# Attends of two steps run together in every second step of a multi-head attention loop

## Chip, cores and metric

The kernel runs on one core of a Trainium2 chip. The metric is the device time of one execution in microseconds; the time before is the median of three runs.

## What is computed

The reference chains four layers on x of 8 x 256 x 32 x 32: two multi-head attention layers (group norm, 8 heads of 32 channels, residual), one single-head attention layer, and a whitening and colouring layer. The change touches the two multi-head layers only. Cut to what matters, each of them is

```python
h = _group_norm(xf, gn_gamma, gn_beta)
q, k, v = jnp.split(einsum('oc,bcn->bon', w_qkv, h) + b_qkv, 3, axis=1)
sim = einsum('bhdi,bhdj->bhij', q, k) * scale        # 1024 x 1024 for each head
out = einsum('bhij,bhdj->bhid', softmax(sim), v)
x = x + einsum('oc,bcn->bon', w_out, out) + b_out
```

## The kernel before

Names of engines: PE is TensorE, DVE VectorE, ACT ScalarE, POOL GpSimd, SP SyncE. `multi_head_layers` works in 16 units (2 layers x 8 images): 15 in a hardware loop, the last one written out behind it. A unit has two groups `s` of 4 heads, and a group 16 steps: a quarter of the queries (256) against a pair of key blocks, so steps 4q to 4q+3 are one quarter. The engines follow fixed orders and are tied by semaphores alone; nothing is planned at run time.

One step on PE (the loop `unit`, L780 to 820, in this order):

- `burst` (L687): four matmuls, one for each head, of the group to come, into `quad_ps`, four PSUM banks. It first waits until DVE's `reduce_burst` (L843) has read the burst before (`quad_free`). The maxima of 16 bursts make the row maximum of a group.
- `scores` for heads 0 and 1 (L698), two matmuls each, into the next bank of `ring_ps`. The ring has three banks, so each tile waits until the tile three places earlier was read.
- `attend_before` (L726) for the step two before (`LAG`): 8 products of probabilities and values and 4 of pair sums, float32, into `avs_ps` (L716, L721). It waits for POOL's addition (`add_done`).
- `scores` for heads 2 and 3.
- the item of this step, if it has one: a tile in the ring for other work. V projects values (L667 to 669), Q and K project queries and keys for the next unit (L655 to 657), O is the output projection of the image before (L678 to 680), T transposes row maxima (L685), G sums group statistics. `ITEM_AT` and `OUT_AT` give the steps: V at 2 and 3, O at 5 to 8 (group 0 only), G at 6 (group 1 only), Q at 9 and 10, K at 11 and 12, T at 13, in both groups where not said otherwise. The quarter's `avs_ps` is whole after the attend in step 4q+1 of the next quarter.

DVE in each step: `reduce_burst`; in steps 1, 5, 9 and 13 `invert` (L877: transpose, reciprocal, transpose back of the sums, behind ACT's copy `take_avs`); group statistics; then what the step's item needs: `high` and `low` (L864, L870) for Q and K, `add_residual` (L888) for O, the row operation `maxima_as_rows` (L856) for T. ACT: four `exponentials` (L511), between them in some steps `take_avs` (L529, behind head 1's, steps 1, 5, 9, 13), `high_part` (L534), `norm` (L542, group 0, steps 4 to 7) and `take_v` (L522). POOL: `add_pair` (L432) of a step's probabilities into one of two `pair_sum` buffers, then `divide`, `low_part`, `split_h` (L422, which the first Q item waits for) and the coefficients of the norm. SP issues the stacks of queries and keys.

Of the kernel before, what the change touches and what calls it, by code (L numbers as in the profile page):

```python
# [14 lines left out]
F32 = mybir.dt.float32  # L15
F16 = mybir.dt.float16
I32 = mybir.dt.int32
ALU = mybir.AluOpType
# [3 lines left out]
P = 128  # L22
B = 8
# [112 lines left out]
RING = 3  # L136

ITEM_AT = {2: ("V", 0), 3: ("V", 1), 9: ("Q", 0), 10: ("Q", 1), 11: ("K", 0), 12: ("K", 1), 13: ("T", 0)}
OUT_AT = {5: ("O", 0), 6: ("O", 1), 7: ("O", 2), 8: ("O", 3)}
# [4 lines left out]
SPLIT_AT = {6: 0, 8: 1}  # L144
# [16 lines left out]
def item_at(s, step, last):  # L161

    if step in ITEM_AT:
        kind = ITEM_AT[step][0]
        if last and (kind in "QK" or s == 1):
            return None
        return ITEM_AT[step]
    if s == 0:
        return OUT_AT.get(step)
    return ("G", 0) if step == STATS_ITEM and not last else None  # L170


def ring_entries(last):

    out = []
    for s in range(NG):
        for step in range(STEPS):
            out += [(s, step, g, "S") for g in range(HG)]
            item = item_at(s, step, last)
            if item:  # L180
                out.append((s, step, HG, item[0]))
    return out
# [70 lines left out]
def multi_head_layers(nc, t, x_in, w_in, vec_in):  # L253

    X, vec, eps, gmat, ident = t["X"], t["vec"], t["eps"], t["gmat"], t["ident"]
    with ExitStack() as ctx:
        def sb(name, shape, dt):
            return ctx.enter_context(nc.sbuf_tensor(name, shape, dt))
# [15 lines left out]
        h_full = sb("h_full", [P, CB, N], F32)  # L274
# [4 lines left out]
        pair_sum = [sb(f"pair_sum{i}", [P, HG, QUARTER], F32) for i in range(2)]  # L279
# [4 lines left out]
        inv_sum = sb("inv_sum", [P, QUARTER], F32)  # L284
# [136 lines left out]
        def _(pool):  # L421
            def split_h(n, k):  # L422
                pool.wait_ge(h_made, n * CB + (k + 1))
                nc.gpsimd.tensor_tensor(h_part[1][:, k, :], h_full[:, k, :], h_part[0][:, k, :], ALU.subtract).then_inc(h_split, 1)  # L424
# [7 lines left out]
            def add_pair(u, s, step):  # L432

                pool.wait_ge(act_free, act_count(u, s, step, HG - 1))
                pool.wait_ge(step_done, step_count(u, s, step - 2))
                probs_of = probs[step % 4]
                nc.gpsimd.tensor_tensor(pair_sum[step % 2][:], probs_of[:, :, 0:QUARTER], probs_of[:, :, QUARTER:2 * QUARTER],  # L437
                                        ALU.add).then_inc(add_done, 1)

            def divide(z, parity):  # L440

                pool.wait_ge(inv_made, z)
                nc.gpsimd.tensor_tensor(avs_sb[parity][:, 0:QUARTER], avs_sb[parity][:, 0:QUARTER], inv_sum[:],
                                        ALU.mult).then_inc(att_made, 1)
# [18 lines left out]
            nc.gpsimd.memset(pair_sum[0][:], 1.0).then_inc(add_done, 1)  # L463
            nc.gpsimd.memset(pair_sum[1][:], 1.0).then_inc(add_done, 1)
# [40 lines left out]
        def _(act):  # L505
# [30 lines left out]
            def norm_ready(n, k, part):  # L536

                act.wait_ge(gn["link"], (n + 1) * CHAIN_LINKS)
                if part == 1:
                    act.wait_ge(h_split, (n - 1) * CB + (k + 1))  # L540

            def norm(b, n, k, part):  # L542

                scale, bias = gn["small"][:, 4, k:k + 1], gn["small"][:, 5, k:k + 1]
                if part == 0:
                    nc.scalar.activation(h_part[0][:, k, :], X[:, b, k, :], ACT.Identity, scale=scale, bias=bias)
                    return
                nc.scalar.activation(h_full[:, k, :], X[:, b, k, :], ACT.Identity, scale=scale,
                                     bias=bias).then_inc(h_made, 1)
# [4 lines left out]
            for k in range(CB):  # L554
                for part in range(2):
                    norm(0, 0, k, part)
# [13 lines left out]

            def unit(u):
                last = is_last(u)
                for s in range(NG):
                    for step in range(STEPS):
                        quarter = step // KEY_PAIRS - 1
                        exponentials(u, s, step, 0)
                        if step % 4 == 3:
                            if s == 0 and quarter == 0:

                                act.wait_ge(ring_full, ring_index(u, 0, 6, HG) + 1)  # L580
                            if s == 0 and quarter == 2:

                                act.wait_ge(ring_full, ring_index(u, 0, 8, HG) + 1)
                            high_part(quarter_count(u, s, quarter), quarter % 2, s if quarter >= 0 else 1 - s,
                                      quarter % QUARTERS)
                        exponentials(u, s, step, 1)
                        if step % 4 == 1:
                            take_avs(step_count(u, s, step - LAG), quarter_count(u, s, quarter), quarter % 2)
                        exponentials(u, s, step, 2)
                        if s == 0 and step in NORM_AT and not last:  # L590
                            norm_ready(u + 1, *NORM_AT[step])
                            if step == min(NORM_AT):
                                act.wait_ge(ring_full, ring_index(u, 0, 3, HG) + 1)
                        exponentials(u, s, step, 3)
                        if s == 0 and step in NORM_AT and not last:
                            norm((u + 1) % B, u + 1, *NORM_AT[step])
                        item = item_at(s, step, last)
                        if not item:
                            continue
                        kind, i = item  # L600
                        bank, count = bank_of(s, step, HG, last), ring_index(u, s, step, HG) + 1
                        if kind == "V":
                            take_v(bank, count, 1 - s, i)
# [8 lines left out]
        def _(pe):  # L612
# [97 lines left out]
            def attend(s, step):  # L710
# [9 lines left out]
                for g in range(HG):  # L720
                    last = nc.tensor.matmul(avs_ps[g * D:(g + 1) * D, QUARTER:2 * QUARTER], ones[:],  # L721
                                            pair_sum[step % 2][:, g, :], start=False, stop=(pair == KEY_PAIRS - 1),
                                            skip_group_check=True)
                last.then_inc(step_done, 1)

            def attend_before(u, s, step):  # L726

                s, step = (s, step - LAG) if step >= LAG else (s - 1, step + STEPS - LAG)
                pe.wait_ge(add_done, step_count(u, s, step) - 3)
                if step % KEY_PAIRS == 0:  # L730

                    pe.wait_ge(avs_taken, quarter_count(u, s, step // KEY_PAIRS - 1))
                attend(s % NG, step)
# [37 lines left out]
            for g in range(HG):  # L771
# [3 lines left out]
                last = nc.tensor.matmul(avs_ps[at, QUARTER:2 * QUARTER], ones[:], pair_sum[0][:, g, :], start=False,  # L775
# [3 lines left out]

            def unit(u):  # L780
                last = is_last(u)
                after, layer_out = (u + 1) % MHA_UNITS // B, (u + B - 1) // (2 * B)
                for s in range(NG):
# [3 lines left out]
                    for step in range(STEPS):  # L787
# [11 lines left out]
                        attend_before(u, s, step)  # L799
                        scores(u, s, step, 2)  # L800
                        scores(u, s, step, 3)
                        item = item_at(s, step, last)
                        if not item:
                            continue
                        kind, i = item
                        if kind == "Q" and i == 0 and s == 0:
                            pe.wait_ge(h_split, u * CB + 2 * CB)
                        if kind == "O":
                            pe.wait_ge(att_low, quarter_count(u, 0, -1) + 2 * (i // CB))
                        out = wait_bank(u, s, step, HG)  # L810
                        if kind == "V":
                            project_v(out, u // B if s == 0 else after, 1 - s, i)
                        elif kind in "QK":
                            project(out, after, (WQ if kind == "Q" else WK) + s * P, i)
                        elif kind == "O":
                            project_out(out, layer_out, i)
                        elif kind == "T":
                            transpose_max(out, u * NG + (s + 1))
                        else:
                            group_stats(out, u + 2)  # L820
# [3 lines left out]
            for step in range(LAG):  # L824
                attend_before(MHA_UNITS, 0, step)
# [8 lines left out]
        def _(dve):  # L834
# [42 lines left out]
            def invert(z, parity):  # L877
# [7 lines left out]
                nc.vector.transpose(inv_sum[:].rearrange("p (i r) -> p i r", r=32),  # L885
# [1091 lines left out]
```

## Time and profile before

| | |
|---|---|
| median of 3 runs | 2887.4 us (2886.56 to 2888.55) |
| profiled execution | 2891.79 us, its span 2890.1 us, granted TensorE clock 0.964 |
| PE busy | 2571.9 us (89%) |
| DVE busy | 1989.6 us (69%) |
| POOL busy | 1726.3 us (60%) |
| ACT busy | 1630.0 us (56%) |

Busy is the time with an instruction running, over the whole span; the multi-head layers end at about 2075 us and the other two layers take the rest. Matmul ends are modelled by the profiler, so in a timeline the distance from start to start tells more than a duration. A timeline row merges like instructions that follow each other; the bracket at its end is the idle time before the row and what ended it.

### The profile page before, as it was taken

The numbers are of one execution on the slowest core, as the hardware profiler recorded it, in microseconds if no ns is written. First come the engines' busy times: TensorE is split into PE (matmuls) and PEld (weight loads), VectorE is DVE, ScalarE is ACT, GpSimd is POOL, SyncE is SP. The second block draws the span as 40 slices with busy tenths as digits, with TensorE's granted clock in tenths as the row PEclk, the third lists the DMA queues.
The fourth block names the chain that finished last, engine by engine and source line by source line (L and its number), as shares of the span: only waits on it lengthen the run. The fifth ranks groups of instructions, "written<-read, shape, count | busy, mean of one in ns | idle before, by whom it ended". The sixth has DMA issues, their size and how long they took to land. (4 is left out here: it accounts for less than half of the span.)

```text
span 2890.1 us, 69049 instructions
## 1 busy us (share of the span) xinstructions
PE 2571.9 (89%) x25218; PEld 1347.3 (47%) x25218; DVE 1989.6 (69%) x2310; ACT 1630.0 (56%) x2890; POOL 1726.3 (60%) x1148
## 2 busy tenths in 40 slices
PE   3699999999999999999999899999889988996989
PEld 1244444444444444444444444444334444442986
DVE  5787877878787787877878778787155555553344
ACT  1366666666666666666666666666535555544202
POOL 3377777777777777777777677777733233322230
PEclk8799999999999999999999999999999999998999
DMA  4011111010111101111011111101013333334432
GB/s 167 23 24 24 32 28 34 24 24 23 24 42 28 24 23 24 28 27 39 23 24 24 24 38 26 30 24 38 1 30 70 62 65 65 63 62 86 110 89 116
DMA packets 211832, 125.31 MB, mean 43 GB/s; under 512 B 149696, under 2 KB 182464, under 8 KB 211136
## 3 DMA queue, kind: packets, MB, share of 16 engines
q1 hardware_dynamic: 211520, 120.94, 17.7%
q8 instruction: 222, 3.64, 0.5%
q14 instruction: 90, 0.74, 0.1%
HBM read 28.33 MB, written 8.39 MB: 13 GB/s over the span
## 5 line engine op out<-in xcount | busy, mean ns | idle before, releaser
L437 POOL TENSOR_TENSOR pair_sum<-probs 128x1024 f32<-128x1024 f32 x512 | 1212.4, 2368 | 556.3 <-ACT probs L511 556.3
L511 ACT ACTIVATE probs<-ring_ps 128x512 f32<-128x512 f32 x2048 | 1112.1, 600 | 604.1 <-PE ring_ps L704 599.7
L849 DVE TENSOR_REDUCE part_max<-quad_ps 128x4 f32<-128x2048 f32 x512 | 1169.6, 2284 | 229.3 <-PE quad_ps L694 224.5
L704 PE MATMUL ring_ps<-q_stack,k_stack 97*128 97x256 f16 x4096 | 643.7, 278 | 7.7 <-ACT probs L511 5.9
L716 PE MATMUL avs_ps<-probs,v_keys 128*32 128x256 f32 x8224 | 561.5, 391 | 2.2 <-POOL pair_sum L437 2.2
L704 PEld LDWEIGHTS ring_ps<-q_stack,k_stack 97*128 97x128 f16 x4096 | 306.6, 98 | 390.8 <-issue 222.3
L1191 POOL TENSOR_TENSOR prob_part<-prob,prob_part 128x1024 f16<-128x1024 f32 x64 | 136.2, 2127 | 361.9 <-ACT prob_part L1245 361.9
L694 PE MATMUL quad_ps<-k_high,q_high 32*128 32x512 f16 x2048 | 209.3, 399 | 132.9 <-DVE part_max L849 91.9
L721 PE MATMUL avs_ps<-pair_sum,ones 128*32 128x256 f32 x4112 | 320.5, 384 | 0.0
L716 PEld LDWEIGHTS avs_ps<-probs,v_keys 128*32 128x32 f32 x8224 | 216.8, 110 | 205.6 <-issue 103.8
L1329 PE MATMUL s_ps<-ks,qs 128*128 128x512 f16 x768 | 184.5, 392 | 22.3 <-DVE qs L1384 22.2
L694 PEld LDWEIGHTS quad_ps<-k_high,q_high 32*128 32x128 f16 x2048 | 51.9, 91 | 284.5 <-DVE part_max L849 187.9
L721 PEld LDWEIGHTS avs_ps<-pair_sum,ones 128*32 128x32 f32 x4112 | 135.3, 112 | 92.0 <-issue 6.0
L1238 ACT ACTIVATE prob<-prob,s_inv_sum 128x1024 f32<-128x1024 f32 x64 | 73.5, 1149 | 140.5 <-DVE s_inv_sum L1468 140.5
L1233 ACT ACTIVATE prob<-s_ps,s_neg_max 128x1024 f32<-128x1024 f32 x64 | 71.3, 1114 | 116.3 <-DVE s_neg_max L1460 116.3
L655 PE MATMUL ring_ps<-shared,W 128*128 128x512 f16 x256 | 100.2, 391 | 35.3 <-POOL shared L424 35.3
L1329 PEld LDWEIGHTS s_ps<-ks,qs 128*128 128x128 f16 x768 | 76.4, 101 | 117.6 <-issue 29.3
L1295 PE MATMUL item_ps<-probT,vs 128*128 128x512 f16 x272 | 104.7, 385 | 16.3 <-DMA probT<-prob_part 16.3
L881 DVE STREAM_TRANSPOSE turned_sum<-avs_sb 128x256 f32<-128x256 f32 x129 | 56.9, 441 | 89.3 <-ACT avs_sb L529 89.3
L529 ACT COPY avs_sb<-avs_ps 128x512 f32<-128x512 f32 x129 | 75.9, 589 | 66.1 <-PE avs_ps L721 66.1
L1391 DVE SCALAR_TENSOR_TENSOR X<-item_ps,X 128x512 f32 (+1 forms) x34 | 23.5, 692 | 123.1 <-PE item_ps L1297 123.1
L1296 PE MATMUL item_ps<-probT,vs 128*128 128x512 f16 x272 | 104.4, 384 | 0.0
(244 smaller groups left out, 3457.2 us busy)
## 6 DMA issues: line engine op xcount, KB each, us to landing
q_stack<-q_high SPq DMA_DIRECT2D x256, 64.0 KB, 2.0
k_stack<-k_high SPq DMA_DIRECT2D x256, 64.0 KB, 2.0
style<-style_in SPq DMA_DIRECT2D x16, 1024.0 KB, 10.0
X<-x_in SPq DMA_DIRECT2D x8, 1024.0 KB, 15.5
q_stack<-q_low SPq DMA_DIRECT2D x128, 64.0 KB, 2.0
k_stack<-k_low SPq DMA_DIRECT2D x128, 64.0 KB, 2.0
out<-X SPq DMA_DIRECT2D x8, 1024.0 KB, 4.0
probs<-w_in SPq DMA_DIRECT2D x2, 1024.0 KB, 8.6
```

The lines of the kernel that those rows point to most:

```text
L437: nc.gpsimd.tensor_tensor(pair_sum[step % 2][:], probs_of[:, :, 0:QUARTER], probs_of[:, :, QUARTER:2 * QUARTER], ALU.add).then_inc(add_don ...
L511: nc.scalar.activation(probs[step % 4][:, g, :], bank_of(s, step, g, is_last(u)), ACT.Exp, scale=HEAD_SCALE).then_inc(act_free, 1)
L655: nc.tensor.matmul(out, w1, h_part[0][:, k, at], start=(k == 0), stop=False)
L694: last = nc.tensor.matmul(quad_ps[:, g, :], q_high[s][at, i * P:(i + 1) * P], k_high[s][at, half * HALF:(half + 1) * HALF], start=True, st ...
L704: last = nc.tensor.matmul(out[:, kb * QUARTER:(kb + 1) * QUARTER], k_stack[s][0:MAX_ROW + 1, g, j * P:(j + 1) * P], q_stack[s][0:MAX_ROW + ...
L716: nc.tensor.matmul(avs_ps[at, 0:QUARTER], v_keys[s][:, 2 * pair + kb, at], probs[step % 4][:, g, kb * QUARTER:(kb + 1) * QUARTER], start=( ...
L721: last = nc.tensor.matmul(avs_ps[g * D:(g + 1) * D, QUARTER:2 * QUARTER], ones[:], pair_sum[step % 2][:, g, :], start=False, stop=(pair == ...
L849: nc.vector.reduce_max(part_max[:, :, i, half], quad_ps[:], AX.X).then_inc(quad_free, 1)
L1191: nc.gpsimd.tensor_tensor(prob_part[i % 2][1][:], prob[i % 2][:], prob_part[i % 2][0][:], ALU.subtract).then_inc(prob_low, 1)
L1295: nc.tensor.matmul(out, v1, p1, start=(jb == 0), stop=False)
L1296: nc.tensor.matmul(out, v1, p2, start=False, stop=False)
L1329: last = nc.tensor.matmul(s_ps[i % 2][:, half, :], q_part[e][qx][:, k, at], k_part[e][kx][:, k, half * HALF:(half + 1) * HALF], start=(k = ...
```

## The change

The attends of a pair of steps run one behind the other in the odd step, where there were one in each. In even steps the item moves to where the attend was, between the score tiles of heads 1 and 2, and the ring's order with it. Items are spread anew: O goes to steps 5, 6, 8 and 14 of group 0; in group 1, Q goes to 7 and 9, K to 10 and 12. There are four `pair_sum` buffers, so an addition waits for the attend four steps before instead of two. To make room, `h_full` holds one channel half (its second use waits for the split of the first) and the inverse goes into the unused half of `avs_sb` in place of `inv_sum`. The splits of `h` on POOL come at steps 5 and 8 where they came at 6 and 8. The number of instructions of each kind does not change.

```diff
-ITEM_AT = {2: ("V", 0), 3: ("V", 1), 9: ("Q", 0), 10: ("Q", 1), 11: ("K", 0), 12: ("K", 1), 13: ("T", 0)}
-OUT_AT = {5: ("O", 0), 6: ("O", 1), 7: ("O", 2), 8: ("O", 3)}
+PAIR_SUMS = 4
+
+ITEM_AT = (
+    {2: ("V", 0), 3: ("V", 1), 5: ("O", 0), 6: ("O", 1), 8: ("O", 2), 14: ("O", 3),
+     9: ("Q", 0), 10: ("Q", 1), 11: ("K", 0), 12: ("K", 1), 13: ("T", 0)},
+    {2: ("V", 0), 3: ("V", 1), 6: ("G", 0), 7: ("Q", 0), 9: ("Q", 1), 10: ("K", 0), 12: ("K", 1), 13: ("T", 0)},
+)
...
-SPLIT_AT = {6: 0, 8: 1}
+SPLIT_AT = {5: 0, 8: 1}
...
+def item_before(step):
+
+    return step % 2 == 0
...
-            out += [(s, step, g, "S") for g in range(HG)]
+            tiles = [(s, step, g, "S") for g in range(HG)]
             item = item_at(s, step, last)
             if item:
-                out.append((s, step, HG, item[0]))
+                tiles.insert(2 if item_before(step) else HG, (s, step, HG, item[0]))
+            out += tiles
...
-        h_full = sb("h_full", [P, CB, N], F32)
+        h_full = sb("h_full", [P, N], F32)
...
-                pool.wait_ge(step_done, step_count(u, s, step - 2))
+                pool.wait_ge(step_done, step_count(u, s, step - PAIR_SUMS))
...
                 if part == 1:
-                    act.wait_ge(h_split, (n - 1) * CB + (k + 1))
+                    act.wait_ge(h_split, n * CB + k)
...
                         exponentials(u, s, step, 1)
+                        if item_before(step):
+                            take_item(u, s, step)
...
-                if step % KEY_PAIRS == 0:
+                if (step - 1) % KEY_PAIRS == 0:
 
                     pe.wait_ge(avs_taken, quarter_count(u, s, step // KEY_PAIRS - 1))
+                attend(s % NG, step - 1)
                 attend(s % NG, step)
...
                         for g in range(2):
                             scores(u, s, step, g)
-                        attend_before(u, s, step)
-                        scores(u, s, step, 2)
-                        scores(u, s, step, 3)
...
+                        if item_before(step):
+                            emit_item(u, s, step)
                         else:
-                            group_stats(out, u + 2)
+                            attend_before(u, s, step)
+                        for g in range(2, HG):
+                            scores(u, s, step, g)
+                        if not item_before(step):
+                            emit_item(u, s, step)
```

## Rows read from the trace of the kernel before

**Rows 1.** Busy time by stretch: start:end, length, busy of each engine, clock, DMA.

```profile
1000.00:1200.00 200.00, 187.76 (x2179) 93.67 (x2172) 163.09 (x149) 135.20 (x253) 153.13 (x96) 1.00 0.11 26
```

**Rows 2.** List of waits: engine, line, releaser, us in total, times, longest.

```profile
PE quad_ps L694 <- DVE part_max L849: 91.9, 90, 5.5
```

**Rows 3.** Timeline, step without item: start, us, engine, line, output<-input, count.

```profile
1044.85 0.40 PE L694 MATMUL quad_ps<-k_high,q_high 32*128 32x512 f16 x4
...
1045.71 1.07 PE L716 MATMUL avs_ps<-probs,v_keys 128*32 128x256 f32 x16
...
1047.15 0.61 PE L704 MATMUL ring_ps<-q_stack,k_stack 97*128 97x256 f16 x4
...
1047.69 0.40 PE L694 MATMUL quad_ps<-k_high,q_high 32*128 32x512 f16 x4
```

**Rows 4.** Timeline of PE: a Q or K item, and a V item (24 rows).

```profile
1028.35 0.61 PE L704 MATMUL ring_ps<-q_stack,k_stack 97*128 97x256 f16 x4
1028.79 0.38 PE L655 MATMUL ring_ps<-shared,W 128*128 128x512 f16 x1
...
1030.18 0.40 PE L694 MATMUL quad_ps<-k_high,q_high 32*128 32x512 f16 x4
...
1057.66 0.22 PE L667 MATMUL ring_ps<-W,shared 128*128 x1
...
1059.10 0.39 PE L694 MATMUL quad_ps<-k_high,q_high 32*128 32x512 f16 x4
```

**Rows 5.** Timeline: a reduce, the burst that waited for it, its reduce.

```profile
1096.02 2.26 DVE L849 TENSOR_REDUCE part_max<-quad_ps 128x4 f32<-128x2048 f32 x1
...
1098.34 0.40 PE L694 MATMUL quad_ps<-k_high,q_high 32*128 32x512 f16 x4 [0.52 <-DVE part_max L849]
...
1098.78 2.29 DVE L849 TENSOR_REDUCE part_max<-quad_ps 128x4 f32<-128x2048 f32 x1 [0.51 <-PE quad_ps L694]
```

**Rows 6.** Timeline: reduces behind other DVE work (K, O, inverse), and T's.

```profile
1031.08 0.75 DVE L874 SCALAR_TENSOR_TENSOR k_low<-ring_ps,qk_bias,k_high 128x512 f16<-128x512 f32 x1
1031.74 2.28 DVE L849 TENSOR_REDUCE part_max<-quad_ps 128x4 f32<-128x2048 f32 x1
...
1007.64 0.40 PE L694 MATMUL quad_ps<-k_high,q_high 32*128 32x512 f16 x4
...
1008.58 2.28 DVE L849 TENSOR_REDUCE part_max<-quad_ps 128x4 f32<-128x2048 f32 x1
...
1109.14 0.61 PE L704 MATMUL ring_ps<-q_stack,k_stack 97*128 97x256 f16 x4
...
1111.06 2.25 DVE L849 TENSOR_REDUCE part_max<-quad_ps 128x4 f32<-128x2048 f32 x1
...
1095.84 0.24 DVE L861 TENSOR_SCALAR neg_max<-ring_ps 32x128 f16<-32x128 f32 x1
```

**Rows 7.** Timeline: exponentials, an addition, a norm, a split.

```profile
1047.58 2.06 ACT L511 ACTIVATE probs<-ring_ps 128x512 f32<-128x512 f32 x4 [0.78 <-PE ring_ps L704]
1048.82 2.37 POOL L437 TENSOR_TENSOR pair_sum<-probs 128x1024 f32<-128x1024 f32 x1 [0.48 <-ACT probs L511]
...
1011.34 1.24 ACT L548 ACTIVATE h_full<-X,gn_small 128x1024 f32 x1
...
1018.08 2.13 POOL L424 TENSOR_TENSOR shared<-h_full,shared 128x1024 f16<-128x1024 f32 x1
```

**Rows 8.** Timeline of PE: first bursts of two units, and a second burst.

```profile
980.07 0.61 PE L694 MATMUL quad_ps<-k_high,q_high 32*128 32x512 f16 x4 [3.02 <-DMA q_stack<-q_high]
...
984.48 0.40 PE L694 MATMUL quad_ps<-k_high,q_high 32*128 32x512 f16 x4
...
1103.99 0.40 PE L694 MATMUL quad_ps<-k_high,q_high 32*128 32x512 f16 x4 [2.75 <-DMA q_stack<-q_high]
```

**Rows 9.** Timeline of PE: attends of the last unit, second half (no bursts).

```profile
2059.53 1.07 PE L716 MATMUL avs_ps<-probs,v_keys 128*32 128x256 f32 x16
...
2062.37 1.07 PE L716 MATMUL avs_ps<-probs,v_keys 128*32 128x256 f32 x16
```

## Prediction before the change was run

> **What bounds the kernel now.** I read first the busy time by stretch, then the list of waits, then the timeline of single steps. In a stretch of the multi-head layers TensorE is busy 188 of 200 us at full clock, VectorE 163, GpSimd 153, ScalarE 135 [rows 1]. TensorE is the bound; among its waits the largest is that of the burst (the four maximum matmuls into `quad_ps`) for VectorE's reduce of the burst before, 91.9 us in 90 places [rows 2]. The timeline gives the parts of a step without an item [rows 3]: burst to attend 0.86, attend 1.44, two score tiles 0.54 (so burst to first tile 0.32); some 2.85 us from burst to burst. Two tiles with an item behind them take 0.44 [rows 4], so about 0.11 is lost wherever the array changes from one tile shape to another; a step has four such changes. A Q, K or O item adds 1.39 up to the next burst (1.28 of matmuls and a change), a V item 1.44 [rows 4].
>
> VectorE is hardly behind. `quad_ps` is one buffer: the reduce starts 0.44 after its burst, takes 2.26 to 2.29, and the next burst follows 0.06 later [rows 5]. So two bursts are never closer than 2.78. Today each step has 2.85 us of TensorE work between bursts, and the turn fits with 0.07 to spare.
>
> **What the change does to a step pair.** The burst stays at the head of every step, and VectorE's order (reduce, then the inverse, then the item) stays too. The attends of two steps go into the odd step. Take a pair's time as G (even burst to odd burst) + W (what the first odd tile waits beyond its 0.33) + H (the odd burst to the next even one, without W).
>
> H: 0.33 + 0.54 + two attends 2.73 (2 x 1.33 and one change of 0.11 behind them, of which one is saved) + 0.54 = 4.14; with a Q, K or O item 0.45 + 1.39 in place of the last 0.54, 5.44; V 5.49; T about 4.40.
>
> Gain: a pair has six changes of shape for eight. By the rows 2 x 0.11 x 256 pairs = 54 us at most. The page TensorEngine Tiling (Key Properties) of the Trainium skill says that a change of tiling mode drains the array; the 0.11 agrees with it, and a kernel that felt this rule alone would take the time of rival (a).
>
> Loss 1, the turn of the burst. In the even step the attend is gone, so without an item TensorE has 0.33 + 0.98 = 1.31 us of work until the next burst, and G is 2.78 all the same. With a Q, K, V or O item it has 2.6 and the turn still decides. The surplus of TensorE work in the odd step can't be lent to the even one, as each engine runs in order. A pair without items takes 2.78 + 4.14 = 6.92 for 5.69.
>
> Loss 2, VectorE starts the even reduce late. Behind an odd Q or K item its high and low parts stand ahead of the reduce, which starts 1.56 after the burst [rows 6]: G = 1.56 + 2.28 + 0.06, say 3.91. Behind an odd O item 0.94: G = 3.28. Behind the step that takes a quarter's sums (steps 1, 5, 9, 13) with no item the inverse stands ahead; the reduce starts 1.92 after the first tile behind the attends [rows 6], which is 1.38 after the even burst: G = 3.72. After step 13 the row operation (0.24, [rows 6]) comes too: G about 3.68. Before, 2.85 or 4.14 us of TensorE work hid these.
>
> Loss 3, the even item's bank. The item now stands third of five in a ring of three, so the first odd tile waits until it is read. VectorE reads Q, K and O items only behind the reduce of their step, Q and K for 1.47 (0.75 twice, [rows 6]), O for one pass of the same size, taken as 0.75: W = 1.08 for Q or K, 0.41 for O. V is read by ScalarE in time.
>
> ScalarE and GpSimd: four exponentials back to back take 2.06, the first starting 0.43 after its tile, and an addition takes 2.37 [rows 3, 7]. In a pair without items the odd step's last exponential ends 1.01 after the even burst, the addition about 3.45, and the attends start at 2.78 + 0.87 = 3.65: covered with 0.15 to 0.2 to spare. If that cover goes, attends wait for the addition, and what is queued behind them on TensorE (tiles, item, burst) waits too. Deeper buffers (four pair sums) thus remove a wait that was not the late one. In steps 4 to 7 normalisation (1.24 each, [rows 7]) makes ScalarE late once: step 8's tiles come through at 3.73 instead of 2.78. The split for Q in step 9 starts behind step 8's addition, ends at about 9.0 and still holds Q back 1.5 us (2.13 long, [rows 7]). DMAs on SP are neither added nor moved past work that they wait for; their issue follows ScalarE's count as before. Smaller `h_full` and the inverse in `avs_sb` add a wait for the first split, done by 5.3 in pair 6-7 when its normalisation runs at 8.8: nothing.
>
> **The sum**, pair by pair, steps 0-1 to 14-15. Group 0: 6.92, 9.21, 8.23, 7.83, 10.70, 10.43, 9.39, 8.24 = 70.95; before, burst to burst, these are 5.70, 8.63, 7.54, 8.28, 10.12, 8.28, 8.38, 6.28 = 63.21. Group 1: 6.92, 9.21, 6.92, 9.17, 9.36, 9.13, 8.26, 7.82 = 66.79, before 56.33. (The two halves and the unit are seen in three bursts: 980.07 and 1103.99 in [rows 8], 1044.85 in [rows 3]; 123.92 is 63.21 + 56.33 + 2.75 and a slow first step of 1.56.) Example, 10-11 of group 0 (Q even, K odd): 3.91 + 1.08 + 5.44 = 10.43. A unit is thus 18.2 us longer; 15 looped units make 273. The wait at the loop's turn (2.75, [rows 8]) stays. The last unit has no bursts in its second half; there attend to attend is 2.84 a step [rows 9], and a pair becomes the chain two tiles, exponential of the last (1.55), addition (2.47), attends (2.73) = 6.75 for 5.68: some 8 us over its eight pairs, 7 in its first half, 1 at its end: 16. Together 289. The profiled execution is 2890.1 span and 1.7 around it, 2891.8; its median is 4.4 lower. 2887.4 + 289 = 3176.
>
> Unknown costs: the saved change, between 0 and 0.11 each (the nearest row is the 0.11, which I take; without it +54). Losses 2 and 3, with normalisation and split, carry about 260 of the 289: if VectorE were always ready the unit would be 16 x 6.92 + 9.8 for odd items = 120.5, only 1 us over before. If the additions come 0.3 late in each pair, +75.
>
> **The rivals.** (a) The drains count and nothing else: 2887.4 - 54 = 2833. It is the case in which the even step's wait is hidden, and it decides as soon as the burst's turn fits the even step's work, that is, if a reduce took under about 0.8 us or burst and reduce had a second buffer. The 2.28 of every reduce and the 0.06 behind it speak against it [rows 5]. 3%.
> (b) Only the turn counts, VectorE's late starts being absorbed elsewhere: 15 x 1 + 10 for the last unit, 2912; with half of losses 2 and 3 about 3045. For it: VectorE's sum of work is under TensorE's. Against it: each of those starts is seen in the rows, and ring and reduce order are fixed. 14%.
> (c) The clock falls in the new waits. After the 3.02 us wait at a unit's turn the first step took 4.41 instead of 2.85 us, after the 2.75 us one it did not [rows 8]; so 1.56 is the price of one fall. Waits here come to 2.4 us in pieces in pairs 10-11 and 12-13. If four such places a unit each cost 1.56, 15 x 4 x 1.56 = 94: 3270. 14%. The page TensorE: Matmul & The Clock Gate (Why this matters for your kernels) of the Trainium skill warns that idle gaps between bursts of matmuls bring the clock down; the two rows show one case that agrees and one that doesn't.
> (d) No change: gains and losses within 6 us of each other. It needs (b) with no loss at all. 2%.
>
> **How the numbers follow.** 67% for the forecast, 3080 to 3235. The range takes in half of (c) and the late additions: 3070 to 3275; below it lie (a), (d) and the lower half of (b). Chances: faster by over 0.2% (what a measurement of this kernel can tell) 3%, within it 2%, slower 95%.
>
> **What would show it.** In the profile after: TensorE's wait at the burst for VectorE's reduce grows from 92 us to some 200 to 300; score tiles wait for the reads of Q, K and O; the burst-to-burst distance from even to odd is 2.8 in pairs without items and 3.9 behind Q and K; two attends run without a gap in about 2.7. The reduce stays at 2.28. Wrong would be: even steps of 1.3 us, odd tiles that do not wait for an even item, or a granted clock under 0.95 in these layers.

## The result, and the profile after

The changed kernel takes 3279.7 us (median of 4 runs, 3273.9 to 3285.0) for 2888.0 of the kernel before in the same series: a ratio of 1.1355, 95% interval 1.1338 to 1.1372. It is 391.7 us slower, where the forecast said 289, and lies 4.7 us above the upper end of the range, 3275. The profiled execution has a span of 3280.6 us and a mean granted clock of 0.928 (0.964 before).

Busy time by stretch of the kernel after, columns as in [rows 1]:

```profile
1000.00:1200.00 200.00, 169.20 (x1771) 82.62 (x1772) 128.99 (x115) 110.32 (x205) 124.61 (x79) 0.91 0.11 25
```

TensorE is busy 169 us of 200 where [rows 1] had 188, and the clock is 0.91 for 1.00. Every engine has less to do per microsecond: nothing became the bound by its amount of work. The list of waits, columns as in [rows 2]:

```profile
PE quad_ps L703 <- DVE part_max L867: 184.4, 223, 5.3
...
PE ring_ps L713 <- DVE k_low L892: 46.2, 45, 1.1
...
PE ring_ps L713 <- DVE q_low L892: 27.2, 30, 1.1
```

The burst's wait for the reduce doubles against [rows 2], and tiles wait for VectorE to read the even item, as Loss 3 said. The costliest groups (line, engine, operation, tile, shape, count | busy, mean ns of one | idle before, releaser):

```profile
L867 DVE TENSOR_REDUCE part_max<-quad_ps 128x4 f32<-128x2048 f32 x512 | 1169.2, 2284 | 346.3 <-PE quad_ps L703 342.6
...
L725 PE MATMUL avs_ps<-probs,v_keys 128*32 128x256 f32 x8224 | 638.4, 435 | 8.4 <-POOL pair_sum L443 8.4
```

The row of the attends in the kernel before:

```profile
L716 PE MATMUL avs_ps<-probs,v_keys 128*32 128x256 f32 x8224 | 561.5, 391 | 2.2 <-POOL pair_sum L437 2.2
```

The reduce has kept its 2284 ns. The same 8224 matmuls of the attend take 435 ns each where the kernel before has 391; the timeline below shows why: a part of them ran at half clock. Attends wait 8.4 us for additions in the whole execution (2.2 before), so the cover of 0.15 to 0.2 us held nearly everywhere.

Two pairs from the timeline of TensorE (columns as in [rows 3]). First steps 4 and 5 of group 0, with an O item at the end:

```profile
868.92 0.40 PE L703 MATMUL quad_ps<-k_high,q_high 32*128 32x512 f16 x4
...
871.72 0.40 PE L703 MATMUL quad_ps<-k_high,q_high 32*128 32x512 f16 x4 [0.99 <-DVE part_max L867]
872.05 0.61 PE L713 MATMUL ring_ps<-q_stack,k_stack 97*128 97x256 f16 x4
872.59 1.07 PE L725 MATMUL avs_ps<-probs,v_keys 128*32 128x256 f32 x16
...
873.91 1.05 PE L725 MATMUL avs_ps<-probs,v_keys 128*32 128x256 f32 x16
...
875.32 0.61 PE L713 MATMUL ring_ps<-q_stack,k_stack 97*128 97x256 f16 x4
...
948.03 0.40 PE L703 MATMUL quad_ps<-k_high,q_high 32*128 32x512 f16 x4
...
949.32 0.61 PE L654 MATMUL ring_ps<-gstat,gmat 128*128 128x12 f32 x4 [0.17 <-ACT probs L517]
...
951.63 0.61 PE L703 MATMUL quad_ps<-k_high,q_high 32*128 32x512 f16 x4 [1.01 <-DVE part_max L867]
...
953.14 1.94 PE L725 MATMUL avs_ps<-probs,v_keys 128*32 128x256 f32 x16
...
955.70 1.93 PE L725 MATMUL avs_ps<-probs,v_keys 128*32 128x256 f32 x16
...
958.11 0.61 PE L713 MATMUL ring_ps<-q_stack,k_stack 97*128 97x256 f16 x4
...
959.95 0.39 PE L703 MATMUL quad_ps<-k_high,q_high 32*128 32x512 f16 x4
```

The first pair goes as forecast: 2.80 from even to odd burst with 0.99 of waiting, two attends in 2.73 (872.59 to 875.32). The second, steps 6 and 7 of group 1 (from 948.03), has the same two attends in 4.97 (953.14 to 958.11), 1.94 us for 1.07 in each set of 16. The clock shows why, in two stretches of that pair (columns as in [rows 1]):

```profile
948.00:953.10 5.10, 3.84 (x25) 1.54 (x24) 4.16 (x6) 3.54 (x8) 3.75 (x3) 0.78 0.01 3
953.10:958.10 5.00, 5.00 (x49) 2.18 (x48) 1.49 (x1) 1.11 (x3) 2.21 (x2) 0.54 0.00 0
```

In the thin even step TensorE gives out 25 matmuls in 5.1 us; then, while it is busy for 5.00 of 5.00, the granted clock is 0.54, near the lower of its two levels (1.2 of 2.4 GHz). No single wait in that even step was longer than 1.01 us. Such a place, where the clock goes down and the next matmuls take about twice as long, is called a fall below.

Pair by pair, each distance from even burst to even burst, in the unit from 849.93 to 1000.24 of the kernel after, beside the forecast's sums and, for later, a unit of the run e4 (818.29 to 958.03), one of the two of 13 there in which 0-1 of group 0 did not fall:

| pair | g0: forecast | after | e4 | g1: forecast | after | e4 |
|---|---|---|---|---|---|---|
| 0-1 | 6.92 | **9.78** | 6.93 | 6.92 | **8.57** | 6.94 |
| 2-3 | 9.21 | 9.21 | 9.20 | 9.21 | 9.10 | 9.09 |
| 4-5 | 8.23 | 8.24 | 8.23 | 6.92 | 6.94 | 6.94 |
| 6-7 | 7.83 | 7.93 | 7.94 | 9.17 | **11.92** | 9.05 |
| 8-9 | 10.70 | 10.46 | 10.46 | 9.36 | **10.97** | 9.34 |
| 10-11 | 10.43 | 10.46 | 10.46 | 9.13 | 9.15 | 9.15 |
| 12-13 | 9.39 | 9.27 | 9.27 | 8.26 | 8.17 | 8.17 |
| 14-15 | 8.24 | 8.14 | 8.14 | 7.82 + 2.75 turn | **12.00** | 10.43 |

Eleven of sixteen pairs are within 0.25 us of the forecast. The five in bold are not, and in each an attend ran at half clock. One of them, 0-1 of group 0, comes right behind the loop's turn, where the kernel before falls too: over its units this pair takes 7.53 on average and 5.70 without a fall.

### The profile page after: what moved, and what is told of

The parts are those of the page before. It is cut to its first block and busy times, and to the rows that moved or that the text cites. A ratio compares the mean times of both kernels' runs of the same rounds, so it can differ in the third digit from the quotient of the medians.

```text
span 3280.6 us, 68914 instructions
## 1 busy us (share of the span) xinstructions
PE 2709.0 (83%) x25218; PEld 1399.8 (43%) x25218; DVE 1983.1 (60%) x2310; ACT 1620.3 (49%) x2890; POOL 1724.2 (53%) x1148
## 5 line engine op out<-in xcount | busy, mean ns | idle before, releaser
L867 DVE TENSOR_REDUCE part_max<-quad_ps 128x4 f32<-128x2048 f32 x512 | 1169.2, 2284 | 346.3 <-PE quad_ps L703 342.6
L713 PE MATMUL ring_ps<-q_stack,k_stack 97*128 97x256 f16 x4096 | 671.1, 282 | 120.6 <-DVE k_low L892 46.2
L725 PE MATMUL avs_ps<-probs,v_keys 128*32 128x256 f32 x8224 | 638.4, 435 | 8.4 <-POOL pair_sum L443 8.4
L703 PE MATMUL quad_ps<-k_high,q_high 32*128 32x512 f16 x2048 | 215.6, 411 | 217.8 <-DVE part_max L867 184.4
L725 PEld LDWEIGHTS avs_ps<-probs,v_keys 128*32 128x32 f32 x8224 | 265.4, 123 | 257.3 <-issue 138.9
L730 PE MATMUL avs_ps<-pair_sum,ones 128*32 128x256 f32 x4112 | 347.0, 412 | 0.0
L730 PEld LDWEIGHTS avs_ps<-pair_sum,ones 128*32 128x32 f32 x4112 | 145.9, 123 | 117.6 <-issue 45.5
L1347 PE MATMUL s_ps<-ks,qs 128*128 128x512 f16 x768 | 177.4, 381 | 22.3 <-DVE qs L1402 22.2
L885 DVE TENSOR_SCALAR q_high<-ring_ps,qk_bias 128x512 f16<-128x512 f32 x60 | 44.9, 749 | 100.3 <-PE ring_ps L666 100.0
```

The source lines that it names most:

```text
L703: last = nc.tensor.matmul(quad_ps[:, g, :], q_high[s][at, i * P:(i + 1) * P], k_high[s][at, half * HALF:(half + 1) * HALF], start=True, st ...
L713: last = nc.tensor.matmul(out[:, kb * QUARTER:(kb + 1) * QUARTER], k_stack[s][0:MAX_ROW + 1, g, j * P:(j + 1) * P], q_stack[s][0:MAX_ROW + ...
L725: nc.tensor.matmul(avs_ps[at, 0:QUARTER], v_keys[s][:, 2 * pair + kb, at], probs[step % 4][:, g, kb * QUARTER:(kb + 1) * QUARTER], start=( ...
L867: nc.vector.reduce_max(part_max[:, :, i, half], quad_ps[:], AX.X).then_inc(quad_free, 1)
L1347: last = nc.tensor.matmul(s_ps[i % 2][:, half, :], q_part[e][qx][:, k, at], k_part[e][kx][:, k, half * HALF:(half + 1) * HALF], start=(k = ...
```

## The experiments

Theory T: the loss is the burst's turn, VectorE's late reduces and the even item's bank, as forecast, and the clock's falls on top, which follow from the idle time in thin even steps. Rivals: it is only the turn; it is the joined attends or the new buffers themselves; the idle time, not the clock, holds all of it.

| run | what it is | median us | ratio to before, 95% | clock |
|---|---|---|---|---|
| e1 | after, reduce of half the scores | 3047.0 | 1.0540 (1.0512 to 1.0569) | 0.962 |
| e2 | before, reduce of half the scores | 2819.8 | 0.9755 (0.9730 to 0.9781) | 0.971 |
| e3 | after, even items last | 3183.3 | 1.1027 (1.0995 to 1.1059) | 0.935 |
| e4 | after, filler in thin even steps | 3168.5 | 1.0954 (1.0920 to 1.0989) | 0.965 |
| e5 | before, second split a step earlier | 2848.5 | 0.9852 (0.9826 to 0.9878) | 0.970 |
| e6 | after, odd burst between the attends | 3254.1 | 1.1258 (1.1223 to 1.1294) | 0.949 |
| e7 | before, with the new buffers | 2891.4 | 1.0006 (0.9991 to 1.0021) | 0.967 |
| e8 | e1 and e3 together | 3029.0 | 1.0470 (1.0438 to 1.0502) | 0.951 |
| e9 | e3 and e4 together | 3124.5 | 1.0835 (1.0817 to 1.0854) | 0.958 |
| e10 | e1, e3 and filler | 3010.3 | 1.0433 (1.0416 to 1.0450) | 0.966 |

The clock is the mean of the profiled execution. Unit means below are over the 13 units between the 14 turns that the timeline of TensorE shows.

**e4: the clock alone.** Thin even steps repeat the last score tile (same operands, same bank), 4 or 6 times, in the time in which TensorE waits anyway:

```diff
+FILL = ({0: 4, 4: 4}, {0: 4, 4: 4, 6: 4, 8: 6, 14: 6})
...
+                for _ in range(1 + (FILL[s].get(step, 0) if g == HG - 1 and not is_last(u) else 0)):
                     for kb in range(2):
```

> The changed kernel with idle time of TensorE filled: in even steps without a large item (0 and 4 of both groups, 6, 8 and 14 of group 1) the last score tile is computed five or seven times over, 0.87 or 1.30 us more of matmuls where TensorE waits for the reduce. Outputs are as before. Theory (the 100 us by which the pair sum fell short are the clock at its lower level in the attends behind thin even steps): granted clock up from 0.928 to 0.95 or more, 3130 to 3200. Rival (the clock is a mark of the waits and costs nothing by itself, or something else took the 100 us): 3270 to 3300, or slower by the added work.

3168.5 us: 111 us less for more work. Steps 6 and 7 of group 1 in e4, timeline of TensorE:

```profile
911.89 0.40 PE L704 MATMUL quad_ps<-k_high,q_high 32*128 32x512 f16 x4
...
913.65 1.71 PE L715 MATMUL ring_ps<-q_stack,k_stack 97*128 97x256 f16 x12
915.50 0.39 PE L704 MATMUL quad_ps<-k_high,q_high 32*128 32x512 f16 x4
...
916.37 1.07 PE L727 MATMUL avs_ps<-probs,v_keys 128*32 128x256 f32 x16
...
917.69 1.05 PE L727 MATMUL avs_ps<-probs,v_keys 128*32 128x256 f32 x16
```

and the clock of the same two stretches:

```profile
911.90:916.80 4.90, 4.51 (x41) 2.48 (x44) 4.21 (x6) 3.88 (x9) 3.58 (x3) 1.00 0.00 0
916.80:921.00 4.20, 4.20 (x58) 2.13 (x50) 1.44 (x1) 1.93 (x5) 2.65 (x3) 1.00 0.00 0
```

The even step is as long as before (3.61 for 3.60), since the reduce sets it; but the clock is 1.00 and the pair takes 9.05 for 11.92. In the table above the two units differ by 10.57 us, and 10.55 of it lies in the five bold pairs. The mean unit goes from 149.6 to 141.6, which is 8.0: the fall behind the turn stays in 11 of 13 units of e4, and 0-1 of group 0 only goes from 9.57 to 8.92 on average. The forecast's pairs, with the turn and one slow first step, make 142.05. So the forecast's part is there nearly to the microsecond, and the clock in thin steps is the rest. The page TensorE: Matmul & The Clock Gate (A second HAM failure mode: psum-queue depth-cycling) of the Trainium skill tells of a kernel that cycles through PSUM banks and whose clock goes up and down with the small idle times between groups of matmuls; the trace agrees, at the 0.54 above and the 1.00 with the idle time filled.

**e1 and e2: the turn.** `reduce_burst` reads half of each burst's scores, in the kernel after and in the kernel before:

```diff
-                nc.vector.reduce_max(part_max[:, :, i, half], quad_ps[:], AX.X).then_inc(quad_free, 1)
+                nc.vector.reduce_max(part_max[:, :, i, half], quad_ps[:, :, 0:HALF // 2], AX.X).then_inc(quad_free, 1)
```

> The changed kernel, but VectorE's reduce of a burst reads only half of the keys of each burst (256 of 512 columns), so the maxima come from half of the scores; all else is kept. The reduce should fall from 2.28 to some 1.2 us and the turn of quad_ps from 2.78 to 1.7. Theory (burst turn plus VectorE's late starts): the late starts shrink too, but in pairs without items the pair-sum addition is next in line (ready 3.5 after the even burst, where the attends now start at 3.65), so those win only 0.15; behind Q and K about 1.0 to 2.0 each. Summed by pairs some 7.7 us a unit, 115 in 15 units, and fewer falls of the clock: 3100 to 3170. Rival 1, the turn of the burst is the whole cost: back to 2850 to 2930. Rival 2, the turn is not what counts: 3260 to 3290.

> The kernel before with the same half reduce (maxima from half of the scores), as a control. TensorE waits 92 us for the reduce there, so all theories expect 2800 to 2835; the gap between this run and the changed kernel with the half reduce is what pairing the attends costs when the reduce is cheap: by the theory 270 to 350 us, by the rival that the turn is the whole cost under 100.

The kernel before gains 68 us, the kernel after 233. Steps 4 to 7 of group 1 in e1, timeline of TensorE:

```profile
987.47 0.40 PE L703 MATMUL quad_ps<-k_high,q_high 32*128 32x512 f16 x4
...
989.20 0.40 PE L703 MATMUL quad_ps<-k_high,q_high 32*128 32x512 f16 x4
...
993.45 0.39 PE L703 MATMUL quad_ps<-k_high,q_high 32*128 32x512 f16 x4
...
995.99 0.39 PE L703 MATMUL quad_ps<-k_high,q_high 32*128 32x512 f16 x4
...
997.25 1.07 PE L725 MATMUL avs_ps<-probs,v_keys 128*32 128x256 f32 x16 [0.33 <-POOL pair_sum L443]
```

With the reduce at 1.23 the even step takes 1.73 (989.20 less 987.47), the turn's new length, for 2.80. That the turn sets the even step is shown. The last row is what came next in line: attends wait for POOL's addition, 23.8 us in the execution for 8.4. e1 came out below what T expected: in pairs 4-5 behind a V item the addition had been done early (5.98 where T put 6.8), and most of the clock's falls went too (0.962 for 0.928); the one behind the turn stays, and one in 8-9 of group 1 in 8 of 13 units. e1 lies 121 us below e4, where falls are gone in another way. Of this, by the profiled executions, 96 lie in the 15 units, where T's pairs had made 115, and 14 ahead of the loop, where 19 bursts with their reduces come first. Against its control, e1 is still 227 us slower; T had put 270 to 350, the rival that the turn is all of it under 100. The rival falls: pairing costs more than the turn.

**e3: the even item's place.** Items of even steps behind all four score tiles, as in odd steps:

```diff
-                tiles.insert(2 if item_before(step) else HG, (s, step, HG, item[0]))
+                tiles.append((s, step, HG, item[0]))
...
-                        if item_before(step):
-                            emit_item(u, s, step)
-                        else:
+                        if not item_before(step):
                             attend_before(u, s, step)
```

> The changed kernel with the items of even steps behind all four score tiles, as in odd steps, instead of between them (ring order, ScalarE's and TensorE's order follow); steps of the items and paired attends are kept. Theory: the wait of the first odd score tile for the even item's read (1.08 behind Q and K in four pairs a unit, 0.41 behind O in three) goes, since two attends lie ahead of the tile that then needs that bank: 5.5 us a unit, 83 in all, 3185 to 3215. Rival, the place of the item does not matter since the reduce or the clock decides: 3260 to 3295. Rival, four tiles in a row starve on the ring: over 3300.

3183.3, 96 us less, 2 us under the range of the theory. Pairs with Q or K even lose their wait: 10-11 of group 0 goes from 10.46 to 9.34, 12-13 from 9.27 to 8.15, the 1.12 that Loss 3 put at 1.08. But pair 0-1 of group 0, which has no item, goes from 9.78 to 6.94 in the unit at 819.38 (9.57 to 7.99 on average): a fall that didn't come. And 8-9 of group 0 grows from 10.46 to 11.48. Its timeline:

```profile
851.69 0.40 PE L700 MATMUL quad_ps<-k_high,q_high 32*128 32x512 f16 x4
...
854.33 0.39 PE L710 MATMUL ring_ps<-q_stack,k_stack 97*128 97x256 f16 x2 [1.22 <-ACT probs L517]
...
855.22 0.63 PE L685 MATMUL ring_ps<-att_part,W 128*128 128x512 f16 x1
...
857.49 0.61 PE L700 MATMUL quad_ps<-k_high,q_high 32*128 32x512 f16 x4
```

Step 8's tiles now wait 1.22 for exponentials behind the normalisation, and the item stands behind them: 5.80 to the odd burst for 3.45. Here too the clock fell: a matmul of the O item takes 0.63 for 0.38. Two of the 13 units have the order without the fall: 4.53 to the odd burst, and 10.35 for the pair, a little less than the kernel after. So the growth of 8-9 is clock as well.

**e9: e3 with the filler**, to tell e3's two shares apart.

> The changed kernel with the items behind all four tiles and TensorE's idle time in thin even steps filled as in the run with the filler alone (the last tile computed five or seven times over). Theory (the even item's bank and the clock are separate costs that add up): the two alone took 96 and 111 us from 3280, so about 3075, at most 3110 as one fall in group 0 has no filler; granted clock 0.955 or more. Rival (they work on the same time): 3140 to 3185.

3124.5, between the two answers: the expectation took e3's 96 us whole, and over a third of it was clock. Against e4 the gain is 44 us, and the mean unit goes from 141.6 to 138.8. In pairs without a fall the order saves 4.1 us a unit, 62 in 15: mainly 1.11 in 10-11 and 1.12 in 12-13 of group 0, 1.12 and 0.50 in the same pairs of group 1, and 0.3 each in 6-7 and 14-15 of group 0, less 0.29 and 0.23 in the 2-3 pairs. Falls take 1.4 back: in 8-9 of group 0, which has no filler (10.34 without a fall, 11.13 on average), and behind the turn. So Loss 3, placed better, is worth about 62, and the rest of e3's 96 was falls that happened not to come.

**e8 and e10: half reduce and items last**, without and with the filler ({6: 4, 8: 6, 14: 4} in group 1).

> The changed kernel with the half reduce (maxima from half of the scores) and the items behind all four tiles together, to see what of the loss is left against the kernel before with the half reduce (2820). Theory: the wait for the even item's read goes as it did alone (some 80 to 96 us), 2950 to 2970; the 130 to 150 left are attends that wait for the addition in pairs without items, the last unit (about 16), what is left of VectorE's late starts, and the clock. Rival (the two remedies work on the same wait): 3020 to 3050.

> The kernel with half reduce (maxima from half of the scores) and items last, which lost 70 us or so to a lower clock in steps 6 and 8 of group 1 and at the turn of a group (pairs of 10.0 there where the half reduce alone had 8.3), with filler in steps 6, 8 and 14 of group 1. Theory (clock given back): 2950 to 2985, clock 0.96 or more. Rival (the items' place saves nothing once the reduce is short): 3015 to 3035.

Both theories missed. e8 gains 18 us on e1 where the theory had carried over e3's 96; the time lies in the range of its rival (3020 to 3050), but the two remedies do not work on the same wait. The direct savings are there (10-11 of group 0 9.92 to 8.98, 12-13 8.73 to 7.79, 10-11 of group 1 8.69 to 7.68), 2.9 us a unit. Falls take 1.8 back, on average over the units: 9.27 to 9.96 in 8-9 of group 1, which now falls in each unit, 8.37 to 8.87 in 6-7 and 6.81 to 7.32 in 0-1 of group 1. The filler then gives 19 us, not 45 to 80: in 8-9 of group 1 the repeats themselves are longer than the idle time (8.99, where e1's units without a fall have 8.27). With all three, 190 us over e2 remain. They sit in the pairs (14-15 of group 0 7.74 for 6.04, 0-1 of group 1 6.81 for 5.69); no run here takes them apart further.

**e6: another order.** The odd step's burst between its two attends, so that TensorE has more work ahead of it:

```diff
                 attend(s % NG, step - 1)
+                if between:
+                    between()
                 attend(s % NG, step)
```

> The changed kernel with the burst of odd steps moved from the head of the step to between its two attends; nothing else. The reduce of the even burst then has the even step, two score tiles and an attend to run in. Rival (the turn of quad_ps alone is the cost): the wait for the reduce in even steps goes and the time falls to 3000 to 3100. Theory: the pair is starved in three ways at once; without the turn, the odd step's second tile still waits for ScalarE (bank of the even step's third tile), the attends for the addition (3.5 after the even burst), the first odd tile for the read of Q, K and O items, and the next burst for its own reduce: pairs without items from 6.9 to some 7.5, so no gain: 3270 to 3420.

3254.1: the rival, that this order mends the loss, falls; the time is 16 us under T's range. The end of group 0 and pair 0-1 of group 1, timeline of TensorE:

```profile
919.02 0.40 PE L703 MATMUL quad_ps<-k_high,q_high 32*128 32x512 f16 x4
919.35 1.07 PE L725 MATMUL avs_ps<-probs,v_keys 128*32 128x256 f32 x16
...
921.82 0.39 PE L703 MATMUL quad_ps<-k_high,q_high 32*128 32x512 f16 x4 [0.43 <-DVE part_max L873]
...
924.85 1.07 PE L725 MATMUL avs_ps<-probs,v_keys 128*32 128x256 f32 x16 [0.25 <-POOL pair_sum L443]
...
926.29 0.39 PE L703 MATMUL quad_ps<-k_high,q_high 32*128 32x512 f16 x4
...
929.08 0.40 PE L703 MATMUL quad_ps<-k_high,q_high 32*128 32x512 f16 x4 [0.43 <-DVE part_max L873]
```

Now the way from the odd to the even burst is the thin one: 2.80 with 0.43 of waiting (919.02 to 921.82), and a pair without items takes 4.47 + 2.79 = 7.26 for 6.94 (from 921.82 to 929.08). In such pairs the turn only changes sides. On average 6-7 and 8-9 of group 1 are 2.1 and 2.8 us shorter than in the kernel after, where the clock fell, and other pairs are longer (10-11 of group 0 12.13 for 10.45).

**e7: the buffers alone.** The kernel before with four pair sums, the small `h_full`, the inverse in `avs_sb` and the splits at steps 5 and 8:

```diff
+PAIR_SUMS = 4
-SPLIT_AT = {6: 0, 8: 1}
+SPLIT_AT = {5: 0, 8: 1}
-        h_full = sb("h_full", [P, CB, N], F32)
+        h_full = sb("h_full", [P, N], F32)
-        inv_sum = sb("inv_sum", [P, QUARTER], F32)
```

> The kernel before with all of the change that is not order: four pair-sum buffers (the addition waits for the attend four steps back), h_full for one half with its wait for the first split, the inverse in avs_sb, the splits at steps 5 and 8. Attends and items stay as before. Theory: none of these waits was the late one: 2880 to 2895. Rival (part of the loss lies in the smaller buffers): 2900 or more. Rival (the additions were held by two buffers): under 2875.

2891.4, no difference that can be measured: the loss is all in the new order, and the forecast's "nothing" for the buffers holds. No run takes the joined attends apart from the new steps of the items.

**e5: a wait seen on the way.** In the kernel before, Q in step 9 waits for the second split on POOL (its length is in [rows 7], the wait in the list of waits below). The split goes a step earlier, ahead of step 8's addition:

```diff
-SPLIT_AT = {6: 0, 8: 1}
+SPLIT_AT = {6: 0, 7: 1}
```

> The kernel before with one number changed: the second split of h on GpSimd comes in step 7 instead of step 8 (ahead of the addition of step 8). TensorE waits 35.3 us in 16 places for that split ahead of the first Q item, 1.66 us a unit. Theory: that wait goes, since the split then ends about 1.6 us before TensorE is there, and the addition of step 8, 2.1 us later, has some 1.7 us to spare until its attend: 25 us, 2856 to 2870. Rival: the addition of step 8 is late and TensorE waits there instead: 2880 to 2895.

2848.5 us, faster than both kernels, with a gain of 39.5 us on the one before against 25 or so. POOL's timeline:

```profile
877.34 2.14 POOL L424 TENSOR_TENSOR shared<-h_full,shared 128x1024 f16<-128x1024 f32 x1
879.43 2.38 POOL L437 TENSOR_TENSOR pair_sum<-probs 128x1024 f32<-128x1024 f32 x1
```

and the list of waits, of the kernel before and of e5:

```profile
PE ring_ps L655 <- POOL shared L424: 35.3, 16, 10.4
...
PE ring_ps L655 <- POOL shared L424: 10.4, 1, 10.4
```

The 16 waits of Q, 35.3 us in the kernel before, are one, the first. Pair 8-9 of group 0 takes 8.29 for 10.12: 1.83 in each of 15 units is 27 us. Nearly all of the other 12 lies in 0-1 of group 0 behind the turn, 7.53 to 6.79 on average, 11 us in 15 units: its fall comes in fewer units and costs less. Why is not shown.

## Why the prediction was wrong

**The sign and the mechanism of the 289 held.** The turn of 2.78 was 2.80; two attends, 2.73, were 2.73; G was 3.90 behind Q and K (3.91), 3.69 behind the inverse (3.72), 3.68 behind step 13 (3.68); W was 1.12 (1.08). In the last unit the attends of two pairs are 6.73 to 6.92 apart, forecast 6.75, and wait for the addition (timeline of TensorE in the kernel after):

```profile
2437.55 1.07 PE L725 MATMUL avs_ps<-probs,v_keys 128*32 128x256 f32 x16 [0.56 <-POOL pair_sum L443]
...
2444.28 1.07 PE L725 MATMUL avs_ps<-probs,v_keys 128*32 128x256 f32 x16 [0.56 <-POOL pair_sum L443]
```

The mean unit of e4, where the falls left are those behind the turn that the kernel before has too, is 141.6 - 124.4 = 17.2 longer than the mean unit of the kernel before; the forecast said 18.2.

Three terms were off within that. Behind O, G was 3.46 for 3.28: the 0.94 of [rows 6] stands behind the O item of step 6, but the odd O item is in step 5, where VectorE has the inverse to do as well, and there the trace of the kernel before has 1.12 from burst to reduce:

```profile
1003.50 0.40 PE L694 MATMUL quad_ps<-k_high,q_high 32*128 32x512 f16 x4
...
1004.62 2.28 DVE L849 TENSOR_REDUCE part_max<-quad_ps 128x4 f32<-128x2048 f32 x1
```

Step 8 of group 0 took 3.45 to the odd burst for 3.73. And 2 x 1.33 and 0.11 make 2.77, not the 2.73 that went into the sum; that 2.73 was then measured is luck, worth 10 us over 15 units. In the same way 2 x 0.11 x 256 is 56, not 54.

**The step that failed: the clock was costed at nothing in the sum.** The forecast kept the full clock in every new pair and left the falls to rival (c), at 14%, as an alternative to the sum where it was a term of it. Measured, it is 149.6 - 141.6 = 8.0 us a unit, 120 in 15 units; 111 by the medians of the kernel after and e4. The sign that the forecast itself had named as wrong, a granted clock under 0.95 in these layers, came: 0.91 in the stretch from 1000 to 1200. The 17.2 and 8.0 make 378 in 15 units; from the first burst of the last unit to the end the profiled execution takes 13 us longer than before, forecast at 16.

**Rival (c) had nearly the right size, 94, in the wrong place.** It looked at 10-11 and 12-13, where the waits add up to most. There the clock stayed up: their even steps carry an item. It fell where an even step has no item or a short one: 0-1, 6-7, 8-9 and 14-15 of group 1, in other units 4-5 of group 0 (9.87 for 8.24), and 0-1 of group 0 behind the turn. Not each thin step brings a fall: 4-5 of group 1 had one in 1 of 13 units. The prices were 1.6, as forecast, and 2.85, where both attends were at half clock. That (c)'s size came near is luck.

The two rows of [rows 8], a fall behind 3.02 of waiting and none behind 2.75, suggested a single long wait as the condition. The rest of the trace of the kernel before spoke against it: 11 of its 13 units lose 1.6 to 2.8 us in 0-1 of group 0, one of them behind a wait of 2.52 (7.32 for the pair), and one behind 2.67 loses nothing (5.70). Their first bursts, timeline of TensorE:

```profile
233.51 0.40 PE L694 MATMUL quad_ps<-k_high,q_high 32*128 32x512 f16 x4 [2.67 <-DMA q_stack<-q_high]
...
730.54 0.40 PE L694 MATMUL quad_ps<-k_high,q_high 32*128 32x512 f16 x4 [2.52 <-issue]
```

In the kernel after, 6-7 of group 1 fell with no wait over 1.01. As it stood, sum and falls together, (c) gave 3270, 10 us from the time; it was given too little.

**Rivals (a), (b) and (d)** fall. Against (b), that VectorE's late starts are absorbed elsewhere, speak the 3.90 and 3.69 above, and e1 against e2: 227 us are left with the wait at the burst down to 42.4.

**A sign misjudged:** the burst's wait, 184.4, stayed under the 200 to 300 that the forecast named, because part of the waiting stands ahead of tiles (46.2 and 27.2 for K and Q) instead of bursts.

**The expectations of e8 and e9** missed in the same way as the prediction: they added savings from runs in which the clock differed. That of e1 allowed for fewer falls, but not that most would go.

## What to carry to other kernels

Joining work in every second step leaves the other step thin, and a partner with one buffer (here burst and reduce, 2.8 us) sets its length whatever the average load says: compare the thinnest step with the turn, not the sum of work with the sum of time. Where a thin, half-idle step stands ahead of dense matmuls, put those matmuls into the sum at the lower clock, as a term and not as a rival. To see what the clock holds, fill the idle time with repeats of work that is there already: what comes back was clock. Savings of two edits that were measured at different clocks do not add up (e3's 96 us were 44 on top of the filler).

## What was not expected of the hardware

- More matmuls made the kernel faster: e4 adds 32 repeated tiles a unit and takes 111 us less.
- The clock fell behind steps in which no wait was over 1.01 us (0.54 in 953.10 to 958.10); apart from the pair behind the turn and its wait of 2.47, the longest ahead of any fall in that unit was 1.59.
- The same step with the same work falls in one unit and not in the next: in e1 units of some 133.2 and 136.5 us alternate without a pattern, 1.6 us of the difference in 0-1 of group 0 and 1.6 in 8-9 of group 1, on average no other pair by over 0.1. A saving under some 3 us a unit can thus appear or vanish with the falls, as in e3 and e8.
